# A GNN kernel on one core: the first pass over the nodes reordered, and the copy of the turned h1 rows moved to ScalarE

## The chip, the cores and the metric

One core of a Trainium2 chip runs the whole program. The metric is the device time of one execution in microseconds; lower is better. The core has five engines with queues of their own: TensorE (PE, matrix products and transposes, into PSUM banks), VectorE (DVE), ScalarE (ACT), GpSimd (POOL, here mostly the issue of indirect gathers), and SyncE (SP), whose queue issues most of the DMA. They meet only through semaphores.

## What is computed

Four graph layers on 50000 nodes with 128 features and 25000 edges, each followed by a residual sum and a layer norm: SAGE (two convolutions), a relational attention layer, a GCN layer and a GIN layer.

```python
x = _layernorm(x + SAGE(x, src, dst, Wl1, bl1, Wr1, Wl2, bl2, Wr2))   # h = relu(agg @ Wl + bl + h @ Wr), twice
x = _layernorm(x + GAT(x, W, att_src, att_dst, bias, rel_w, edge_type))
x = _layernorm(x + GCN(x, weight, bias))
x = _layernorm(x + GIN(x, edge_attr, ...))
```

For a node that receives no edge, every layer depends on its own row alone.

## The kernel before

The program runs in stages: preparation and index work, then `first_pass`, then one or more stages for each layer over the rows that have edges. Only `first_pass` is touched here. It streams two things side by side:

- stream "n": all nodes, as if none had an edge, 98 groups of 512 rows. A group is loaded (`load`), turned by TensorE (`turn_x`, into B[4]), copied by ScalarE (`copy_x`, XT), multiplied by wr1 (`mul_h1`, into B[6]), made H1T (`relu_h1`), multiplied by wr2 (`mul_h2`, B[6] again), made H2T (`relu_h2`) and added to XT (`add_y`, YT). H1T is also turned back into rows (`turn_h1`, into B[7]) and copied out (`take_h1`, H1R). YT goes through `mul_mix` (products with pair_mix, into B[2] and B[3]), whose halves give X1R and Y2 (`scale_x1`, `scale_y2`) with the spread sp1; then X2R, Y3 and X3R with the spreads sp2 and sp3. In the profile Y2 and Y3 both appear as dn_Y. H1R, X1R, X2R and X3R are stored to four tables (`store`).
- stream "e": the edges, 98 groups of 256. GpSimd gathers the source rows XS and the own rows XD from x. XS is turned (`turn_s`, into B[4]) and summed along equal destinations (`total`, AG); XD is turned (`turn_d`, into B[6]), copied (`copy_d`, XDT), multiplied (`mul_b`, B[1]) and given a bias (`add_bias`, BASE); AG is multiplied (`mul_a`, B[5]); `join` adds both into MIX, `relu_h` makes HR, `store_h` stores it. `keep` stores XD itself. Beside this, `rank` and `match` find positions of source nodes (`step` on GpSimd makes their input).

Every engine goes through a written list of pieces once per step. An entry names its stream, its lag and its piece: at step s, ("n", 2, f) does f for group s - 2. With the lags there are 103 steps. Buffers exist twice, so group g waits until group g - 2 has let go. An engine's list is the order of its work; nothing overtakes. `clear` on TensorE is the wait for those that read a bank, counted over the lag between the two pieces. The lists before are the lines in the diff below that begin with a minus sign, and for GpSimd:

```python
run(pool, ("e", 0, gather_src), ("e", 0, gather_own), ("e", 1, step))
```

`gather_src` waits until `turn_s` has read the buffer, `gather_own` until `turn_d` has and until `keep` of two groups before has landed. `feed_ends` (SP, one step ahead) waits for the gathers whose index buffer it refills.

Of the kernel before, what the change touches and what calls it, by code (L numbers as in the profile page):

```python
# [21 lines left out]
D = 128  # L22
# [90 lines left out]
def need(eng, sem, value):  # L113

    if not (isinstance(value, int) and value <= 0):
        eng.wait_ge(sem, value)
# [453 lines left out]
class Chain:  # L570
# [5 lines left out]
    def on(self, eng):  # L576
        def link(ins):
            self.count += 1
            ins.then_inc(self.sem, 1)
            eng.wait_ge(self.sem, self.count)  # L580
        return link
# [312 lines left out]
def first_pass(kit, k, x, src, x_own):  # L894
# [12 lines left out]
    with ExitStack() as ctx:  # L907
# [33 lines left out]
        def run(eng, *line):  # L941

            def body(at_n, at_e):
                for stream, lag, stage in line:
                    g = (at_n if stream == "n" else at_e)(lag)
                    if g is not None:
                        stage(*g)
            two_streams(eng, GD, GE, LAG, body)

        def gone(stored_sem, h, b):  # L950

            return (stored_sem[b], h * 16)

        with nc.Block() as block:
# [23 lines left out]
            @block.sync  # L978
            def _(sp):
                def load(g, h, b):  # L980
                    need(sp, xt_turned, g - 1)
                    sp.dma_start(X[b][:, :], rows(x, g)).then_inc(x_in[b], 16)

                def store(dram, buf, written, landed):
                    def stage(g, h, b):
                        sp.wait_ge(written, g + 1)
                        if isinstance(g, int) and g == GD - 1:

                            sp.wait_ge(landed[1 - b], 16 * ((g - 1) // 2 + 1))
                        sp.dma_start(rows(dram, g), buf[b][:, :]).then_inc(landed[b], 16)  # L990
                    return stage

                def feed_ends(g, h, b):
                    kit.hold("sp", sp, (src_arrived[b], h * 32), (own_arrived[b], h * 32))
                    sp.dma_start(ends[b][:, :, :], k.ends_i[:, bass.ds(g * 2, 2), :]).then_inc(ends_fed[b], 16)

                def load_asked(g, h, b):
                    need(sp, stepped, g - 1)
                    n = min(E2, k.E - g * E2) if isinstance(g, int) else E2
                    sp.dma_start(ASK[b][:, 0:n], src[bass.ds(g * E2, n)].rearrange("(a n) -> a n", a=1).to_broadcast(  # L1000
                        [k.NR, n])).then_inc(ask_in[b], 16)

                def keep(g, h, b):
                    kit.hold("sp", sp, (own_arrived[b], (h + 1) * 32))
                    sp.dma_start(pair_rows(x_own, g, 0), two(XD[b])).then_inc(kept[b], 16)

                def store_h(g, h, b):
                    sp.wait_ge(hr, g + 1)
                    sp.dma_start(pair_rows(k.tab[0], g, N), two(HR[b])).then_inc(stored[b], 16)

                feed_ends(0, 0, 0)
                run(sp, ("e", -1, feed_ends), ("n", 0, load), ("e", 0, load_asked), ("n", 3, store(k.tab[1], X1R, x1, x1_out)),
                    ("n", 4, store(k.tab[0], H1R, h1r, h1_out)), ("n", 4, store(k.tab[2], X2R, x2, x2_out)),
                    ("n", 5, store(k.tab[3], X3R, x3, x3_out)), ("e", 5, store_h), ("e", 1, keep))
                for s in (h1_out, x1_out, x2_out, x3_out):
                    for b in range(2):
                        sp.wait_ge(s[b], 16 * ((GD - b + 1) // 2))
                for s in (kept, stored):
                    for b in range(2):
                        sp.wait_ge(s[b], 16 * ((GE - b + 1) // 2))  # L1020

            @block.tensor
            def _(pe):
# [3 lines left out]
                def clear(g, lag, *users):  # L1027
                    for read, stream, its_lag, before in users:
                        value = g + (lag - its_lag + before)
                        need(pe, read, min(value, GD if stream == "n" else GE) if isinstance(g, int) else value)  # L1030
# [18 lines left out]

                def mul_h1(g, h, b):  # L1050
                    pe.wait_ge(xt, g + 1)
                    clear(g, 1, (xdt, "e", 1, 1), (h2t, "n", 1, 0))
                    nc.tensor.matmul(B[6][:, :], k.wr1[:, :], XT[b][:, :], start=True, stop=True).then_inc(h1_mul, 1)

                def mul_h2(g, h, b):
                    pe.wait_ge(h1t, g + 1)
                    clear(g, 1, (xdt, "e", 1, 1), (h2t, "n", 1, 0))
                    nc.tensor.matmul(B[6][:, :], k.wr2[:, :], H1T[b][:, :], start=True, stop=True).then_inc(h2_mul, 1)  # L1058

                def turn_e(bank, buf, done):  # L1060
                    for j in range(2):
                        last = nc.tensor.transpose(bank[:, j * T:(j + 1) * T], buf[:, j * T:(j + 1) * T], k.ident[:, :])  # L1062
                    last.then_inc(done, 1)
# [11 lines left out]

                def turn_d(g, h, b):
                    pe.wait_ge(own_arrived[b], (h + 1) * 32)
                    clear(g, 1, (h2t, "n", 1, 0), (xdt, "e", 1, 0))
                    turn_e(B[6], XD[b], d_turned)

                def mul_a(g, h, b):
                    pe.wait_ge(summed, g + 1)
                    clear(g, 2, (joined, "e", 2, 0))
                    mul_e(B[5], AG[b], k.wl1[:, :], a_mul)

                def mul_b(g, h, b):
# [4 lines left out]
                def rank(g, h, b):  # L1091
# [4 lines left out]
                                                k.rank_steps[:, :], start=True, stop=True)  # L1096
                    last.then_inc(ranked, 1)

                run(pe, ("e", 1, turn_d), ("n", 1, turn_x), ("n", 2, mul_mix), ("n", 2, turn_h1), ("e", 1, turn_s),
                    ("n", 1, mul_h1), ("e", 2, rank), ("n", 1, mul_h2), ("e", 1, mul_b), ("e", 2, mul_a))  # L1100

            @block.scalar
            def _(act):
                def on(dst, bank, ready, done, func, free, **more):
                    def stage(g, h, b):
                        for sem in free:
                            need(act, sem, g - 1)
                        act.wait_ge(ready, g + 1)
                        nc.scalar.activation(dst[b][:, :], bank[:, 0:dst[b].shape[1]], func, **more).then_inc(done, 1)  # L1109
                    return stage  # L1110

                def spread(sp, rows_ready, tile):
                    def stage(g, h, b):
                        act.wait_ge(rows_ready, g + 1)
                        sp.on_act(act, k.eps[:, 0:1], lambda j: tile(b, j), g, b)
                    return stage

                def tile_of(buf):
                    return lambda b, j: buf[b][:, j * D:(j + 1) * D]

                def relu_h(g, h, b):
                    need(act, *gone(stored, h, b))
                    act.wait_ge(joined, g + 1)
                    nc.scalar.activation(HR[b][:, :], MIX[b][:, :], ACT.Relu).then_inc(hr, 1)

                copy_x = on(XT, B[4], xt_turned, xt, ACT.Copy, [yt])
                relu_h1 = on(H1T, B[6], h1_mul, h1t, ACT.Relu, [h1_turned, h2_mul], bias=k.bl1_col[:, 0:1])
                relu_h2 = on(H2T, B[6], h2_mul, h2t, ACT.Relu, [yt], bias=k.bl2_col[:, 0:1])
                copy_d = on(XDT, B[6], d_turned, xdt, ACT.Copy, [b_mul])
                run(act, ("e", 4, relu_h), ("n", 4, spread(sp3, y3, tile_of(Y3))),  # L1130
                    ("n", 2, relu_h2), ("n", 3, spread(sp2, y2, tile_of(Y2))), ("e", 1, copy_d),
                    ("n", 1, copy_x),
                    ("n", 2, spread(sp1, mixed, lambda b, j: B[2 + j // 2][:, (j % 2) * 2 * D:(j % 2) * 2 * D + D])),
                    ("n", 1, relu_h1))

            @block.vector
            def _(dve):
                v = nc.vector

                def add_y(g, h, b):  # L1140
                    need(dve, mixed, g - 1)
                    dve.wait_ge(h2t, g + 1)
                    v.tensor_tensor(YT[b][:, :], H2T[b][:, :], XT[b][:, :], ALU.add).then_inc(yt, 1)  # L1143

                def take_h1(g, h, b):
                    need(dve, *gone(h1_out, h, b))
                    dve.wait_ge(h1_turned, g + 1)
                    v.tensor_copy(H1R[b][:, :], B[7][:, :]).then_inc(h1r, 1)

                def scale_x1(g, h, b):  # L1150
                    sp1.invert(dve, g, b)
# [58 lines left out]
                def match(g, h, b):  # L1210
# [7 lines left out]
                    v.tensor_copy(k.before[:, bass.ds(g * 2, 2)], B[0][:, SLOTS:2 * SLOTS + 2:SLOTS + 1]  # L1218
                                  ).then_inc(matched, 1)

                run(dve, ("e", 3, join), ("n", 2, add_y), ("n", 3, take_h1), ("n", 3, scale_x2),
                    ("n", 4, scale_x3), ("n", 3, add_y3), ("e", 1, total), ("n", 2, scale_x1),
                    ("e", 2, match), ("n", 2, scale_y2), ("e", 1, add_bias))

                n = [0]

# [1192 lines left out]
```

## Time and profile before

| | |
|---|---|
| median of 3 runs | 2921.2 us (2919.94 to 2923.8) |
| profiled execution | 2917.82 us, of which the span is 2916.1 us |
| VectorE busy over the span | 70% |
| TensorE busy | 79% |
| ScalarE busy | 62% |
| GpSimd busy | 60% |
| DMA moved | 463.77 MB, mean 159 GB/s |

The shares are means over stages with different limits. The first pass begins near 130 us and ends near 950 us, and has to be read by itself. Times in the profile are microseconds from the start of the span unless marked ns. The end of a TensorE instruction is modelled.

### The profile page before, as it was taken

The numbers are of one execution on the slowest core, as the hardware profiler recorded it, in microseconds if no ns is written. First come the engines' busy times: TensorE is split into PE (matmuls) and PEld (weight loads), VectorE is DVE, ScalarE is ACT, GpSimd is POOL, SyncE is SP. The second block draws the span as 40 slices with busy tenths as digits, with TensorE's granted clock in tenths as the row PEclk, the third lists the DMA queues.
The fourth block names the chain that finished last, engine by engine and source line by source line (L and its number), as shares of the span: only waits on it lengthen the run. The fifth ranks groups of instructions, "written<-read, shape, count | busy, mean of one in ns | idle before, by whom it ended". The sixth has DMA issues, their size and how long they took to land. (4 is left out here: it accounts for less than half of the span.)

```text
span 2916.1 us, 62630 instructions
## 1 busy us (share of the span) xinstructions
PE 2312.1 (79%) x12841; PEld 1726.7 (59%) x12927; DVE 2037.4 (70%) x5247; ACT 1797.5 (62%) x7028; POOL 1749.2 (60%) x1802
## 2 busy tenths in 40 slices
PE   1588888888887566499987879887888868887886
PEld 1266666666665566465555668886666645565554
DVE  6699999999999688779985625554887733333333
ACT  0378888888887466655545656675777733444443
POOL 1266666667674777577744412224666637777776
PEclk9599999999999898899999999998999978889898
DMA  1067777777776676555541237885666632222221
GB/s 34 21 212 238 240 240 241 241 241 239 239 239 225 168 203 193 167 138 141 148 110 59 73 115 223 228 227 165 196 203 202 205 77 71 68 72 67 69 71 53
DMA packets 586428, 463.77 MB, mean 159 GB/s; under 512 B 104785, under 2 KB 482760, under 8 KB 586330
## 3 DMA queue, kind: packets, MB, share of 16 engines
q1 hardware_dynamic: 541992, 375.11, 42.1%
q0 software_dynamic: 43904, 87.26, 11.5%
q10 hardware_dynamic: 462, 0.60, 0.1%
q8 instruction: 28, 0.46, 0.1%
q14 instruction: 42, 0.34, 0.0%
HBM read 233.76 MB, written 231.34 MB: 159 GB/s over the span
## 5 line engine op out<-in xcount | busy, mean ns | idle before, releaser
L962 POOL DMA_INDIRECT dn_XS<-x,dn_ends x196 | 195.2, 996 | 235.1 <-PE dn_bank L1062 146.9
L840 POOL DMA_INDIRECT gi_XS<-tab,gi_src_now x196 | 205.8, 1050 | 101.8 <-issue 58.3
L822 POOL DMA_INDIRECT gc_XS<-tab,gc_src_now x196 | 202.6, 1034 | 102.1 <-PE gc_bank L759 60.7
L962 POOL DMA_INDIRECT dn_XD<-x,dn_ends x196 | 222.7, 1136 | 59.8 <-issue 59.8
L2168 POOL DMA_INDIRECT out<-gi_OUT,gi_now x196 | 214.4, 1094 | 59.7 <-issue 56.4
L1041 PE MATMUL dn_bank<-pair_mix,dn_YT 128*128 128x256 f32 x784 | 194.1, 390 | 49.1 <-DVE dn_YT L1143 49.0
L877 ACT ACTIVATE dn_sp_square<-dn_Y 128x128 f32<-128x128 f32 x784 | 230.0, 296 | 1.6 <-DVE dn_Y L1164 1.3
L822 POOL DMA_INDIRECT ga_XS<-tab,ga_src_now x196 | 186.4, 951 | 65.1 <-issue 57.7
L822 POOL DMA_INDIRECT s_XS<-tab,s_src_now x196 | 191.2, 976 | 56.1 <-issue 43.4
L857 DVE TENSOR_TENSOR_SCAN gi_AG<-same,gi_AG,gi_MS 128x512 f32<-128x512 f32 (+1 forms) x48 | 61.7, 1285 | 201.7 <-ACT gi_MS L2265 201.7
L1041 PEld LDWEIGHTS dn_bank<-pair_mix,dn_YT 128*128 128x128 f32 x784 | 140.9, 189 | 86.1 <-issue 40.0
L877 ACT ACTIVATE dn_sp_square<-dn_bank 128x128 f32<-128x128 f32 x392 | 103.3, 278 | 117.4 <-PE dn_bank L1041 117.4
L1695 PE MATMUL ga_bank<-w_cat,ga_DFT 128*128 128x396 f32 x392 | 157.1, 525 | 5.4 <-DVE ga_Z L1774 5.0
L877 ACT ACTIVATE gi_sp_square<-gi_Y 128x128 f32<-128x128 f32 x196 | 58.1, 297 | 155.2 <-DVE gi_Y L2311 155.2
L877 ACT ACTIVATION_READ_ACCUMULATOR dn_sp_square<-dn_Y 128x1 f32 x784 | 147.9, 189 | 0.0
L1721 ACT ACTIVATE ga_part<-ga_bank,is_type 128x128 f32<-128x128 f32 x196 | 69.3, 364 | 109.7 <-PE ga_bank L1695 106.1
L973 POOL TENSOR_SCALAR dn_STEP<-dn_ASK,rank_from 112x256 f32<-112x256 int32 x98 | 127.0, 1296 | 7.0 <-PE dn_bank L1095 3.5
L1058 PE MATMUL dn_bank<-dn_H1T,wr 128*128 128x512 f32 x196 | 111.2, 650 | 10.2 <-ACT dn_H1T L1109 0.8
L1372 POOL TENSOR_TENSOR gbt_OUT<-gbt_Y,gbt_sp_rstd 128x256 f32<-128x256 f32 x49 | 32.8, 670 | 129.3 <-DVE gbt_sp_rstd L885 126.5
L1164 DVE SCALAR_TENSOR_TENSOR dn_Y<-dn_bank,dn_sp_rstd,bbar_row 128x128 f32<-128x128 f32 x392 | 109.3, 341 | 0.0
L857 DVE TENSOR_TENSOR_SCAN gb_AG<-same,gb_AG,gb_bank 128x512 f32<-128x512 f32 (+1 forms) x48 | 61.4, 1279 | 61.5 <-PE gb_bank L759 61.5
L759 PE MATMUL gi_bank<-ident,gi_XD 128*128 128x128 f32 x196 | 35.0, 307 | 87.0 <-DMA gi_XD<-tab 86.9
(426 smaller groups left out, 8009.2 us busy)
## 6 DMA issues: line engine op xcount, KB each, us to landing
dn_X<-x SPq DMA_DIRECT2D x98, 256.0 KB
tab<-dn_X1R SPq DMA_DIRECT2D x98, 256.0 KB, 3.3
tab<-dn_H1R SPq DMA_DIRECT2D x98, 256.0 KB, 3.4
tab<-dn_X2R SPq DMA_DIRECT2D x98, 256.0 KB, 3.8
tab<-dn_X3R SPq DMA_DIRECT2D x98, 256.0 KB, 3.9
x_own<-dn_XD SPq DMA_DIRECT2D x98, 128.0 KB
tab<-dn_HR SPq DMA_DIRECT2D x98, 128.0 KB
s_XD<-tab SPq DMA_DIRECT2D x49, 256.0 KB
```

The source lines that it names most:

```text
L822: pool.indirect_dma_start(self.bufs[b][:, j * T:(j + 1) * T], None, self.table, bass.IndirectOffsetOnAxis(ap=self.now[b][:, j:j + 1], axis ...
L840: pool.indirect_dma_start(self.bufs[b][:, j * T:(j + 1) * T], None, self.table, bass.IndirectOffsetOnAxis(ap=self.now[b][:, j:j + 1], axis ...
L857: kit.nc.vector.tensor_tensor_scan(out[b][:, :], k.same[:, bass.ds(g * W, W)], messages[b][:, :], 0.0 if first else out[1 - b][:, W - 1:W] ...
L877: last = nc.scalar.activation(self.square[:, j * D:(j + 1) * D], tile(j), ACT.Square, accum_out=self.sums[b][:, j:j + 1])
L962: pool.indirect_dma_start(buf[b][:, j * T:(j + 1) * T], None, x, bass.IndirectOffsetOnAxis(ap=ends[b][:, j, which:which + 1], axis=0)).the ...
L973: nc.gpsimd.tensor_scalar(STEP[b][:, :], ASK[b][:, :], k.rank_from[:, 0:1], None, ALU.is_gt).then_inc(stepped, 1)
L1041: last = nc.tensor.matmul(B[2 + j // 2][:, (j % 2) * 2 * D:(j % 2 + 1) * 2 * D], YT[b][:, j * T:(j + 1) * T], k.pair_mix[:, :], start=True ...
L1058: nc.tensor.matmul(B[6][:, :], k.wr2[:, :], H1T[b][:, :], start=True, stop=True).then_inc(h2_mul, 1)
L1164: last = v.scalar_tensor_tensor(Y2[b][:, j * D:(j + 1) * D], B[2 + j // 2][:, (j % 2) * 2 * D + D:(j % 2 + 1) * 2 * D], sp1.rstd[b][:, j:j ...
L1695: nc.tensor.matmul(B[3 + j][:, 0:R * D + RH], DFT[b][:, j * T:(j + 1) * T], k.w_cat[:, :], start=True, stop=True).then_inc(z_mul, 1)
L1721: nc.scalar.activation(PART[j][:, :], B[3 + j][:, 0:D], ACT.Copy, scale=k.is_type[:, bass.ds(back(g) * G + j, 1), 0]).then_inc(z0, 1)
L2168: pool.indirect_dma_start(out, bass.IndirectOffsetOnAxis(ap=now[b][:, j:j + 1], axis=0), OUT[b][:, j * T:(j + 1) * T], None, bounds_check= ...
```

## The change

Three things. `take_h1`, which copies the rows of h1 from B[7] in PSUM to H1R, goes from VectorE's list at lag 3 to ScalarE's list at lag 2, as an activation with Copy; the store of H1R on SP goes from lag 4 to lag 3. `turn_d` writes B[5] in place of B[6], which it now shares with `mul_a`; the waits of `mul_h1`, `mul_h2`, `turn_d` and `mul_a` follow. The lists of TensorE, ScalarE and VectorE are put in a new order, and on VectorE `scale_x1` and `scale_y2` go from lag 2 to lag 3.

```diff
--- before.py
+++ after.py
@@ -1010,7 +1010,7 @@
 
                 feed_ends(0, 0, 0)
                 run(sp, ("e", -1, feed_ends), ("n", 0, load), ("e", 0, load_asked), ("n", 3, store(k.tab[1], X1R, x1, x1_out)),
-                    ("n", 4, store(k.tab[0], H1R, h1r, h1_out)), ("n", 4, store(k.tab[2], X2R, x2, x2_out)),
+                    ("n", 3, store(k.tab[0], H1R, h1r, h1_out)), ("n", 4, store(k.tab[2], X2R, x2, x2_out)),
                     ("n", 5, store(k.tab[3], X3R, x3, x3_out)), ("e", 5, store_h), ("e", 1, keep))
                 for s in (h1_out, x1_out, x2_out, x3_out):
                     for b in range(2):
@@ -1049,12 +1049,12 @@
 
                 def mul_h1(g, h, b):
                     pe.wait_ge(xt, g + 1)
-                    clear(g, 1, (xdt, "e", 1, 1), (h2t, "n", 1, 0))
+                    clear(g, 1, (h2t, "n", 1, 0))
                     nc.tensor.matmul(B[6][:, :], k.wr1[:, :], XT[b][:, :], start=True, stop=True).then_inc(h1_mul, 1)
 
                 def mul_h2(g, h, b):
                     pe.wait_ge(h1t, g + 1)
-                    clear(g, 1, (xdt, "e", 1, 1), (h2t, "n", 1, 0))
+                    clear(g, 1, (h2t, "n", 1, 0))
                     nc.tensor.matmul(B[6][:, :], k.wr2[:, :], H1T[b][:, :], start=True, stop=True).then_inc(h2_mul, 1)
 
                 def turn_e(bank, buf, done):
@@ -1075,12 +1075,12 @@
 
                 def turn_d(g, h, b):
                     pe.wait_ge(own_arrived[b], (h + 1) * 32)
-                    clear(g, 1, (h2t, "n", 1, 0), (xdt, "e", 1, 0))
-                    turn_e(B[6], XD[b], d_turned)
+                    clear(g, 1, (joined, "e", 2, 0), (xdt, "e", 1, 0))
+                    turn_e(B[5], XD[b], d_turned)
 
                 def mul_a(g, h, b):
                     pe.wait_ge(summed, g + 1)
-                    clear(g, 2, (joined, "e", 2, 0))
+                    clear(g, 2, (xdt, "e", 1, 1), (joined, "e", 2, 0))
                     mul_e(B[5], AG[b], k.wl1[:, :], a_mul)
 
                 def mul_b(g, h, b):
@@ -1096,8 +1096,8 @@
                                                 k.rank_steps[:, :], start=True, stop=True)
                     last.then_inc(ranked, 1)
 
-                run(pe, ("e", 1, turn_d), ("n", 1, turn_x), ("n", 2, mul_mix), ("n", 2, turn_h1), ("e", 1, turn_s),
-                    ("n", 1, mul_h1), ("e", 2, rank), ("n", 1, mul_h2), ("e", 1, mul_b), ("e", 2, mul_a))
+                run(pe, ("n", 1, turn_x), ("n", 2, turn_h1), ("e", 2, rank), ("n", 1, mul_h1), ("e", 1, turn_s),
+                    ("n", 2, mul_mix), ("e", 1, turn_d), ("n", 1, mul_h2), ("e", 1, mul_b), ("e", 2, mul_a))
 
             @block.scalar
             def _(act):
@@ -1123,15 +1123,18 @@
                     act.wait_ge(joined, g + 1)
                     nc.scalar.activation(HR[b][:, :], MIX[b][:, :], ACT.Relu).then_inc(hr, 1)
 
+                def take_h1(g, h, b):
+                    need(act, *gone(h1_out, h, b))
+                    act.wait_ge(h1_turned, g + 1)
+                    nc.scalar.activation(H1R[b][:, :], B[7][:, :], ACT.Copy).then_inc(h1r, 1)
+
                 copy_x = on(XT, B[4], xt_turned, xt, ACT.Copy, [yt])
                 relu_h1 = on(H1T, B[6], h1_mul, h1t, ACT.Relu, [h1_turned, h2_mul], bias=k.bl1_col[:, 0:1])
                 relu_h2 = on(H2T, B[6], h2_mul, h2t, ACT.Relu, [yt], bias=k.bl2_col[:, 0:1])
-                copy_d = on(XDT, B[6], d_turned, xdt, ACT.Copy, [b_mul])
-                run(act, ("e", 4, relu_h), ("n", 4, spread(sp3, y3, tile_of(Y3))),
-                    ("n", 2, relu_h2), ("n", 3, spread(sp2, y2, tile_of(Y2))), ("e", 1, copy_d),
-                    ("n", 1, copy_x),
-                    ("n", 2, spread(sp1, mixed, lambda b, j: B[2 + j // 2][:, (j % 2) * 2 * D:(j % 2) * 2 * D + D])),
-                    ("n", 1, relu_h1))
+                copy_d = on(XDT, B[5], d_turned, xdt, ACT.Copy, [b_mul])
+                run(act, ("n", 2, relu_h2), ("n", 1, copy_x), ("n", 4, spread(sp3, y3, tile_of(Y3))),
+                    ("n", 1, relu_h1), ("n", 2, take_h1), ("e", 4, relu_h), ("n", 3, spread(sp2, y2, tile_of(Y2))), ("e", 1, copy_d),
+                    ("n", 2, spread(sp1, mixed, lambda b, j: B[2 + j // 2][:, (j % 2) * 2 * D:(j % 2) * 2 * D + D])))
 
             @block.vector
             def _(dve):
@@ -1141,11 +1144,6 @@
                     need(dve, mixed, g - 1)
                     dve.wait_ge(h2t, g + 1)
                     v.tensor_tensor(YT[b][:, :], H2T[b][:, :], XT[b][:, :], ALU.add).then_inc(yt, 1)
-
-                def take_h1(g, h, b):
-                    need(dve, *gone(h1_out, h, b))
-                    dve.wait_ge(h1_turned, g + 1)
-                    v.tensor_copy(H1R[b][:, :], B[7][:, :]).then_inc(h1r, 1)
 
                 def scale_x1(g, h, b):
                     sp1.invert(dve, g, b)
@@ -1218,9 +1216,8 @@
                     v.tensor_copy(k.before[:, bass.ds(g * 2, 2)], B[0][:, SLOTS:2 * SLOTS + 2:SLOTS + 1]
                                   ).then_inc(matched, 1)
 
-                run(dve, ("e", 3, join), ("n", 2, add_y), ("n", 3, take_h1), ("n", 3, scale_x2),
-                    ("n", 4, scale_x3), ("n", 3, add_y3), ("e", 1, total), ("n", 2, scale_x1),
-                    ("e", 2, match), ("n", 2, scale_y2), ("e", 1, add_bias))
+                run(dve, ("n", 3, scale_x1), ("n", 3, scale_y2), ("n", 2, add_y), ("e", 3, join), ("e", 1, total), ("n", 4, scale_x3), ("e", 2, match), ("n", 3, scale_x2), ("n", 3, add_y3),
+                    ("e", 1, add_bias))
 
                 n = [0]
```

## Rows read from the trace of the kernel before

**Rows 1.** running total by line: count, ns min/median/max, first and last start

```profile
L1191 DVE TENSOR_TENSOR_SCAN dn_AG<-same,dn_AG,dn_bank x97: 745/747/748, 150.8 to 932.0; 128x256 f32<-128x256 f32 x88, 128x256 f32<-128x256 bf16 x9
```

**Rows 2.** busy time by stretch: each engine, granted clock, DMA share, GB/s

```profile
400.00:600.00 200.00, 175.23 (x884) 126.77 (x884) 190.79 (x563) 163.82 (x781) 137.70 (x123) 1.00 0.75 240
```

**Rows 3.** groups of instructions, 400 to 900 us: busy, mean ns, idle before

```profile
L1191 DVE TENSOR_TENSOR_SCAN dn_AG<-same,dn_AG,dn_bank 128x256 f32<-128x256 f32 x61 | 45.5, 747 | 9.0 <-PE dn_bank L1062 6.9
L877 ACT ACTIVATE dn_sp_square<-dn_bank 128x128 f32<-128x128 f32 x247 | 65.1, 278 | 75.6 <-PE dn_bank L1041 75.6
```

**Rows 4.** VectorE in order of time, start of the pass, then one step

```profile
156.58 0.69 DVE L1173 TENSOR_TENSOR dn_X2R<-dn_Y,dn_sp_rstd 128x512 f32<-128x512 f32 x1
157.31 0.69 DVE L1179 TENSOR_TENSOR dn_Y<-dn_X2R,b_row 128x512 f32<-128x512 f32 x1
...
608.31 0.45 DVE L1215 SCALAR_TENSOR_TENSOR dn_HIT<-dn_bank,src_f,slot_f 128x224 f32<-128x224 f32 x1
...
609.13 1.12 DVE L1164 SCALAR_TENSOR_TENSOR dn_Y<-dn_bank,dn_sp_rstd,bbar_row 128x128 f32<-128x128 f32 x4
610.16 0.41 DVE L1198 TENSOR_TENSOR dn_BASE<-dn_bank,bl_row 128x256 f32<-128x256 f32 x1
...
611.01 0.68 DVE L1143 TENSOR_TENSOR dn_YT<-dn_H2T,dn_XT 128x512 f32<-128x512 f32 x1
611.61 0.68 DVE L1148 COPY dn_H1R<-dn_bank 128x512 f32<-128x512 f32 x1
612.21 0.16 DVE L885 RECIPROCAL dn_sp_rstd<-dn_sp_std 128x4 f32<-128x4 f32 x1
612.41 0.69 DVE L1173 TENSOR_TENSOR dn_X2R<-dn_Y,dn_sp_rstd 128x512 f32<-128x512 f32 x1
613.02 0.17 DVE L885 RECIPROCAL dn_sp_rstd<-dn_sp_std 128x4 f32<-128x4 f32 x1
...
614.65 0.75 DVE L1191 TENSOR_TENSOR_SCAN dn_AG<-same,dn_AG,dn_bank 128x256 f32<-128x256 f32 x1
615.32 0.15 DVE L885 RECIPROCAL dn_sp_rstd<-dn_sp_std 128x4 f32<-128x4 f32 x1
...
616.28 0.45 DVE L1215 SCALAR_TENSOR_TENSOR dn_HIT<-dn_bank,src_f,slot_f 128x224 f32<-128x224 f32 x1
```

**Rows 5.** ScalarE in order of time, the same step

```profile
612.12 0.59 ACT L1109 ACTIVATE dn_XT<-dn_bank 128x512 f32<-128x512 f32 x1
613.77 0.28 ACT L877 ACTIVATE dn_sp_square<-dn_bank 128x128 f32<-128x128 f32 x1 [1.06 <-PE dn_bank L1041]
```

**Rows 6.** TensorE in order of time, the same step

```profile
611.74 1.99 PE L1041 MATMUL dn_bank<-pair_mix,dn_YT 128*128 128x256 f32 x8 [0.33 <-DVE dn_YT L1143]
...
614.01 0.38 PE L1062 MATMUL dn_bank<-ident,dn_XS 128*128 128x128 f32 x2
```

**Rows 7.** issues of the SP queue in order of time

```profile
607.28 0.50 SPq L995 DMA_DIRECT2D dn_ends<-ends_i  x1
...
609.16 0.37 SPq L990 DMA_DIRECT2D tab<-dn_X1R  x1
...
612.61 0.81 SPq L1005 DMA_DIRECT2D x_own<-dn_XD  x1
615.47 0.50 SPq L995 DMA_DIRECT2D dn_ends<-ends_i  x1
```

**Rows 8.** GpSimd in order of time, the gathers of XD

```profile
609.93 0.96 POOL L962 DMA_INDIRECT dn_XD<-x,dn_ends  x1 [0.30 <-issue]
611.19 1.32 POOL L962 DMA_INDIRECT dn_XD<-x,dn_ends  x1 [0.30 <-issue]
```

**Rows 9.** DMA issues: count, size, median us from issue to landing

```profile
tab<-dn_X1R SPq DMA_DIRECT2D x98, 256.0 KB, 3.3
...
tab<-dn_X3R SPq DMA_DIRECT2D x98, 256.0 KB, 3.9
```

**Rows 10.** DMA rate, 400 to 420 us, 40 bins of 0.5 us

```profile
GB/s 402 397 389 373 371 345 192 6 0 62 201 246 262 111 307 410 373 328 389 406 353 345 113 0 0 3 136 270 301 145 203 350 397 356 357 414 391 330 186 65
```

## The prediction, made before the changed kernel ran

> **What bounds the kernel now.** I read the page first. Its chain of what ended last lies wholly in the last stage, so it says nothing of the first pass, which is all that the diff touches. The running totals of the first pass start at 150.8 and 932.0 us, 96 steps apart [rows 1]: (932.0 - 150.8) / 96 = 8.137 us a step. A change of 0.1 us in a step is worth 9.6 us.
>
> Then the busy time by stretch. In 200 us, VectorE is busy 190.8, ScalarE 163.8, TensorE 175.2 at a granted clock of 1.00, GpSimd 137.7, and the DMA share is 0.75 [rows 2]. Per step of 8.137 us that is 7.76, 6.67, 7.13 and 5.60 us; the reader is to see that VectorE has 0.37 us left, ScalarE 1.47, TensorE 1.01.
>
> Then who waits. ScalarE's only real wait is 75.6 us in 500 for the pair_mix product; VectorE's is 9.0 us before the running total, 6.9 of it for TensorE's turn of XS [rows 3]. With 61.4 steps in 500 us these are 1.23 and 0.15 us a step.
>
> Last, one step of VectorE in order of time [rows 4]. It is back to back, but it is also one half of a closed chain. YT starts at 611.01; pair_mix starts on TensorE at 611.74 and its first square on ScalarE at 613.77 [rows 5, 6]; sp1's reciprocal starts at 615.32 and the next YT must wait for X1R, match, Y2, BASE and MIX. From YT to that reciprocal 4.31 us pass, which VectorE fills with the H1R copy, X2R, X3R, Y3 and the total; the total itself waits for turn_s, which TensorE does after pair_mix, from 614.01 [rows 6]. So both VectorE's sum and the chain through TensorE and ScalarE hold the step. Taking the copy off VectorE alone would free 0.60 us in the half that waits for the chain anyway. So the gain has to come from copy and order together.
>
> **The change, part by part.** *take_h1 leaves VectorE.* The copy starts at 611.61 and the reciprocal behind it at 612.21: 0.60 us a step, though the copy's own row has 0.68, because neighbours overlap by 0.08 [rows 4]. I take 0.60. In a sentence that the sum does not need: the Trainium skill, "VectorE: DVE Perf Modes", section "The DRAIN you can't avoid", has the next operation start only once the pipe is empty, which would free 0.68 a step and 7.7 us more in all; the rows show YT ending at 611.69 and the copy starting at 611.61, so the trace does not agree and I stay at 0.60.
>
> *VectorE's wait at the total.* turn_s moves ahead of pair_mix and no longer waits for it. The 0.15 us of idle goes, and with it the lost overlap of about 0.06: 8.137 - 0.15 - 0.06 = 7.93 us is what VectorE needs without waits.
>
> *New neighbours on VectorE.* Today X3R stands between X2R and Y3, which reads X2R. After, Y3 is right behind it. At the start of the pass the trace shows that pair: 156.58 to 157.31, 0.73 us, against 0.61 for X2R with another behind it (612.41 to 613.02) [rows 4]. Cost 0.12. The three reciprocals keep their gaps of some 0.2. VectorE after: 7.93 - 0.60 + 0.12 = 7.45 us.
>
> *take_h1 on ScalarE.* The nearest row is XT, a copy of the same shape out of PSUM: 0.59 us [rows 5]. Bounds: 0.49 if it overlaps both neighbours as the VectorE copy does (0.59 less 0.1), 0.68, what VectorE's copy of the same tile takes [rows 4]. ScalarE then needs 6.67 + 0.59 = 7.26 us, at most 7.35. It is hidden as long as this stays below 7.45; there is 0.1 to 0.3 us of cover, and without it each 0.1 is 9.6 us.
>
> *The chain after the change.* scale_x1 and scale_y2 go to lag 3 and come first, add_y third. X1R takes 615.32 to 616.28 = 0.96 us, Y2 1.03 (609.13 to 610.16), then YT to pair_mix 0.73, pair_mix to the first square 2.03, square to the reciprocal 1.55 [rows 4, 5, 6]: 0.96 + 1.03 + 0.73 + 2.03 + 1.55 = 6.3 us. Match, BASE and MIX, 0.82 + 0.85, are out of it. It stops binding.
>
> *TensorE's order.* An estimate, laid out by hand from the gaps of [rows 4 to 6] and TensorE's 7.13 us in all, with step 7.45 and X1R at 0: pair_mix starts at 2.7 to 2.9, turn_d ends by 5.1, copy_d can start at 5.25 on ScalarE, mul_b and mul_a end by 6.9, the next turn_x and turn_h1 by 0.3 of the next step, rank by 1.2, mul_h1 by 2.1, turn_s by 2.4. The total starts at 3.1, so it has 0.5 us to spare; relu_h1 has about 0.15. TensorE's 7.13 us is under 7.45 (its ends are modelled, so this is a ceiling). XD's turn now uses B[5]: it waits for join (3.1) while it isn't due before 4.7, so nothing; B[6] loses a user, so mul_h1 and mul_h2 lose a wait that did not bind.
>
> *SP's queue.* The X1R store now stands in the step in which scale_x1 runs, and H1R, X2R, X3R, HR, keep and the next feed_ends are behind it. It waits for X1R at about 1.1, and the queue needs 609.16 to 612.61, 3.45 us, until keep is issued [rows 7]. The H1R store one lag earlier is needed, since the copy comes a lag earlier: stored at 1.7, landed 3.3 us later by X1R's row [rows 9], and the buffer is wanted a step later at 2.8. So no stall there. X2R, X3R and HR were written a step before.
>
> *The gather ring.* keep must land before XD's gather overwrites the buffer, that gather must arrive before feed_ends two steps on, and keep is behind it in the queue. keep to landing has no row; above nothing and up to X3R's 3.9, and as it is half their size and behind them all I take X1R's 3.3 [rows 9]; GpSimd starts 0.3 later; two XD gathers 609.93 to 612.51 = 2.58 [rows 8]; to feed_ends at 615.47, 2.96; feed_ends to keep 607.28 to 612.61 = 5.33 [rows 7]. Together 14.5 us in two steps: 7.24 a step, under 7.45. GpSimd's own work is 5.60 and three gaps of 0.3, 6.5 us [rows 2, 8].
>
> **The sum.** The largest of 7.45 (VectorE), 7.26 (ScalarE), 7.24 (ring), 7.13 (TensorE) and 6.5 is VectorE's. 8.137 - 7.45 = 0.687 us, times 96 = 66 us. Ends of the pass and later stages: nothing, as their chains keep their length. The profiled execution took 2917.8 (span 2916.1), so 2851.8; the median shown is 3.4 above the profiled one, so 2855. Four resources within 0.3 us of each other are likelier to add than to save: 7.25 to 7.65 a step, 2836 to 2875, is this case's own range.
>
> **The rivals.**
> 1. *The gather ring binds.* It has 14.9 us at 7.45 and uses 14.5, so 0.4 us more does it. For it: two landings lie in it, and the DMA engines already run at 345 to 402 GB/s in bursts, with idle bins between [rows 10]; the same bytes in less time leave less idle. Against: the early store of H1R and the waiting X1R spread the burst. With 0.55 us more on each landing it is 15.6 / 2 = 7.8 a step: 0.34 x 96 = 32 us, 2889. In a sentence of its own: the Trainium skill, "DMA: Bandwidth & Descriptors", section "Latency and other measured facts", has HBM access slower at high load, which would push this way; no row here prices it.
> 2. *ScalarE and TensorE hand over too tightly.* copy_x waits turn_x, mul_h1 waits copy_x, relu_h1 waits mul_h1, and behind relu_h1 stand the copy of H1, HR, sp2 and copy_d, for which mul_b waits. With 0.5 us of waits on ScalarE: 7.76 a step, 36 us, 2885. For: margin 0.15. Against: ScalarE can run ahead elsewhere.
> 3. *The DMA rate is the limit*, and the step stays at 8.14: 2921. Against: a share of 0.75 and bins at 0 GB/s [rows 2, 10].
> 4. *Slower: the ring grows past today's step.* Place: XD's gather, held by keep, held in SP's queue by the store that now waits for X1R. It decides from 16.3 us for two steps, 1.8 above my sum; with 3 us more it is 8.75 a step, +59 us, 2980. Against: the rate could only fall at that step length, and a lower rate gives no cause for longer landings.
>
> **How the numbers follow.** Forecast case 0.66; rival 1 0.12; rival 2 0.11; rival 3 0.05; rival 4 0.06. Rivals 1 and 2 are faster too, and a part of rival 3: faster by over 0.2% 0.90, within 0.2% (what this measurement can tell from no change) 0.04, slower 0.06. The range of 8 in 10 goes from 2836 (7.25) to 2890 (rivals 1 and 2); outside lie rivals 3 and 4 and the tails of the rest.
>
> **What would show it.** Right: running totals some 7.45 us apart; VectorE over 95% busy with no wait for TensorE's turn_s; X2R to Y3 0.73; ScalarE's copy of H1 0.6; pair_mix waiting for YT; feed_ends still waiting for XD. Wrong: GpSimd idle before XD with keep named (rival 1), ScalarE idle before relu_h1 or copy_d and VectorE before BASE or X2R (rival 2), no idle bins in DMA (rival 3).

## The result, and the profile after

The changed kernel took 2832.38 us (median of 4, 2830.37 to 2834.72) against 2920.57 for the kernel before on the same chip: ratio 0.970, interval 0.9688 to 0.9712, 88 us less. The forecast was 2855 with a range of 2836 to 2890: the direction was right, the gain a third larger than forecast (88 against 66), and the time 3.6 us below the range. The same kernel run later on two other occasions gave 2837.05 against 2919.5 (0.9717, 0.9704 to 0.9730) and 2838.61 against 2918.82 (0.9726, 0.9704 to 0.9748), 82 and 80 us less; both times lie just inside the range.

The profiled execution has a span of 2831.1 us, 85.0 less. First the running total by line (count, min/median/max ns, first and last start), which answers to [rows 1], and the busy time in the same stretch as [rows 2]:

```profile
L1189 DVE TENSOR_TENSOR_SCAN dn_AG<-same,dn_AG,dn_bank x97: 731/739/747, 145.3 to 853.7; 128x256 f32<-128x256 f32 x88, 128x256 f32<-128x256 bf16 x9
...
400.00:600.00 200.00, 182.68 (x978) 138.66 (x977) 191.53 (x597) 192.09 (x892) 140.64 (x137) 1.00 0.82 263
```

(853.7 - 145.3) / 96 = 7.379 us a step, where [rows 1] gave 8.137; 7.45 was forecast. VectorE is busy 95.8% of the time, ScalarE now 96.0% (81.9% before), TensorE 91.3%. The DMA share rose from 0.75 to 0.82. Two of the waits that [rows 3] had are gone or nearly so (400 to 900 us; 9.0 and 75.6 us of idle time before):

```profile
L1189 DVE TENSOR_TENSOR_SCAN dn_AG<-same,dn_AG,dn_bank 128x256 f32<-128x256 f32 x59 | 43.6, 738 | 0.0
L877 ACT ACTIVATE dn_sp_square<-dn_bank 128x128 f32<-128x128 f32 x252 | 65.7, 282 | 2.5 <-PE dn_bank L1041 2.5
```

Where the 85.0 us are, from the same two profiles: (932.0 - 150.8) - (853.7 - 145.3) = 72.8 in the 96 steps; 150.8 - 145.3 = 5.5 ahead of the second running total; the rest, 6.7, after the last one. These 6.7 are 2.0 more for the end of the pass (its last X3R starts 17.3 us after the last running total before, 19.3 after), 6.5 less in the last stage, and some 2 less in stages between that the change does not touch. I come back to the last stage.

VectorE over one step (start, duration, operation), to be held against [rows 4]:

```profile
607.37 0.16 DVE L885 RECIPROCAL dn_sp_rstd<-dn_sp_std 128x4 f32<-128x4 f32 x1
...
608.34 1.12 DVE L1162 SCALAR_TENSOR_TENSOR dn_Y<-dn_bank,dn_sp_rstd,bbar_row 128x128 f32<-128x128 f32 x4
609.37 0.68 DVE L1146 TENSOR_TENSOR dn_YT<-dn_H2T,dn_XT 128x512 f32<-128x512 f32 x1
609.97 0.61 DVE L1204 SCALAR_TENSOR_TENSOR dn_MIX<-dn_bank,rdeg,dn_BASE 128x128 f32<-128x128 f32 x2
610.49 0.74 DVE L1189 TENSOR_TENSOR_SCAN dn_AG<-same,dn_AG,dn_bank 128x256 f32<-128x256 f32 x1
...
611.34 0.69 DVE L1182 TENSOR_TENSOR dn_X3R<-dn_Y,dn_sp_rstd 128x512 f32<-128x512 f32 x1
611.94 0.45 DVE L1213 SCALAR_TENSOR_TENSOR dn_HIT<-dn_bank,src_f,slot_f 128x224 f32<-128x224 f32 x1
...
612.96 0.69 DVE L1171 TENSOR_TENSOR dn_X2R<-dn_Y,dn_sp_rstd 128x512 f32<-128x512 f32 x1
613.76 0.69 DVE L1177 TENSOR_TENSOR dn_Y<-dn_X2R,b_row 128x512 f32<-128x512 f32 x1
614.37 0.42 DVE L1196 TENSOR_TENSOR dn_BASE<-dn_bank,bl_row 128x256 f32<-128x256 f32 x1
614.70 0.17 DVE L885 RECIPROCAL dn_sp_rstd<-dn_sp_std 128x4 f32<-128x4 f32 x1
```

From reciprocal to reciprocal it is 7.33 us, back to back, with no wait for another engine. YT to MIX is 0.60, MIX to the total 0.52. X2R to Y3, which waits for X2R, is 0.80, more than the 0.73 taken from the start of the pass.

ScalarE and TensorE in the same step:

```profile
609.10 0.69 ACT L1109 ACTIVATE dn_H1T<-dn_bank,bl_col 128x512 f32<-128x512 f32 x1
609.68 0.59 ACT L1129 ACTIVATE dn_H1R<-dn_bank 128x512 f32<-128x512 f32 x1
610.16 0.42 ACT L1124 ACTIVATE dn_HR<-dn_MIX 128x256 f32<-128x256 f32 x1
```

```profile
608.82 0.38 PE L1062 MATMUL dn_bank<-ident,dn_XS 128*128 128x128 f32 x2
610.11 1.99 PE L1041 MATMUL dn_bank<-pair_mix,dn_YT 128*128 128x256 f32 x8 [0.92 <-DVE dn_YT L1146]
```

The copy takes 0.59 us on ScalarE and its successor starts 0.48 after it. The turn of XS stands 1.3 us ahead of pair_mix, and TensorE's wait is the one for YT. On GpSimd the gathers of XD wait for keep to land, which they did not before (its row on the page; the last part is what ended the idle time ahead of it):

```profile
L962 POOL DMA_INDIRECT dn_XD<-x,dn_ends x196 | 192.6, 983 | 156.5 <-DMA x_own<-dn_XD 106.9
```

### The profile page after: what moved, and what is told of

Its sections match the earlier page's. It is cut to its first block and busy times, and to the rows that moved or that the text cites. A ratio compares the mean times of both kernels' runs of the same rounds, so it can differ in the third digit from the quotient of the medians.

```text
span 2831.1 us, 62629 instructions
## 1 busy us (share of the span) xinstructions
PE 2274.0 (80%) x12841; PEld 1721.1 (61%) x12927; DVE 1969.9 (70%) x5149; ACT 1836.3 (65%) x7126; POOL 1706.6 (60%) x1802
## 5 line engine op out<-in xcount | busy, mean ns | idle before, releaser
L962 POOL DMA_INDIRECT dn_XD<-x,dn_ends x196 | 192.6, 983 | 156.5 <-DMA x_own<-dn_XD 106.9
L962 POOL DMA_INDIRECT dn_XS<-x,dn_ends x196 | 203.4, 1038 | 98.5 <-DMA dn_ends<-ends_i 52.0
L2165 POOL DMA_INDIRECT out<-gi_OUT,gi_now x196 | 207.2, 1057 | 59.7 <-issue 59.1
L973 POOL TENSOR_SCALAR dn_STEP<-dn_ASK,rank_from 112x256 f32<-112x256 int32 x98 | 115.8, 1182 | 3.8
L1053 PE MATMUL dn_bank<-dn_XT,wr 128*128 128x512 f32 x196 | 105.8, 621 | 0.7 <-ACT dn_XT L1109 0.7
L759 PE MATMUL s_bank<-ident,s_XS 128*128 128x128 f32 x196 | 34.8, 304 | 87.4 <-DMA s_XS<-tab,s_src_now 87.3
```

The source lines that it names most:

```text
L962: pool.indirect_dma_start(buf[b][:, j * T:(j + 1) * T], None, x, bass.IndirectOffsetOnAxis(ap=ends[b][:, j, which:which + 1], axis=0)).the ...
L973: nc.gpsimd.tensor_scalar(STEP[b][:, :], ASK[b][:, :], k.rank_from[:, 0:1], None, ALU.is_gt).then_inc(stepped, 1)
L2165: pool.indirect_dma_start(out, bass.IndirectOffsetOnAxis(ap=now[b][:, j:j + 1], axis=0), OUT[b][:, j * T:(j + 1) * T], None, bounds_check= ...
```

## The experiments

**The two halves of the change, apart.** order_only puts the copy back on VectorE, now behind add_y at lag 2, and keeps the rest, the turn of XD in B[5] included; copy_only takes the kernel before and moves only the copy. The cuts show the entries of the lists alone; the piece itself moves with them.

```diff
 order_only, against the changed kernel
-  act: ("n", 2, take_h1),
+  dve: ("n", 2, add_y), ("n", 2, take_h1), ("e", 3, join)
 copy_only, against the kernel before
-  dve: ("n", 3, take_h1),
+  act: ("n", 4, spread(sp3, ...)), ("n", 3, take_h1), ("n", 2, relu_h2)
```

> The changed kernel with the copy of h1 back on VectorE, behind add_y at lag 2; all lists else in the new order. If VectorE's own sum sets the step (7.38 us measured after the change), it gets 0.60 us back: 7.98 us a step, +58 us on 2832, so 2890. If the new order alone brought the gain because it opened the chain through pair_mix, it stays at 2832 to 2840.

> The kernel before with only the copy of h1 on ScalarE, lag 3 as it was, orders as before. If the chain YT, pair_mix, sp1 squares, reciprocal, X1R, match, Y2, BASE, MIX, YT holds the step, it stays at 7.98 to 8.1 us: 2905 to 2921, and VectorE shows the freed 0.60 us as waits for ScalarE's root of sp1 or for turn_s. If VectorE's sum alone set the step, 0.60 us a step goes: about 2863.

Against the kernel before, order_only has 2889.96 us, ratio 0.9900 (0.9879 to 0.9921), and copy_only 2920.36, ratio 1.0006 (0.9995 to 1.0016). The running totals of both, first order_only:

```profile
L1189 DVE TENSOR_TENSOR_SCAN dn_AG<-same,dn_AG,dn_bank x97: 727/733/748, 143.8 to 905.5; 128x256 f32<-128x256 f32 x88, 128x256 f32<-128x256 bf16 x9
```

```profile
L1191 DVE TENSOR_TENSOR_SCAN dn_AG<-same,dn_AG,dn_bank x97: 732/739/749, 151.1 to 940.8; 128x256 f32<-128x256 f32 x88, 128x256 f32<-128x256 bf16 x9
```

These are 7.93 and 8.23 us a step. In copy_only VectorE waits where it did not before, and ScalarE still waits (engine, line, for whom, us in 400, times, longest):

```profile
DVE dn_sp_rstd L885 <- ACT dn_sp_std L880: 31.2, 49, 0.8
```

```profile
ACT dn_sp_square L877 <- PE dn_bank L1041: 39.3, 49, 0.9
```

So the copy was worth nothing by itself: what it left free on VectorE became a wait for sp1's root, 0.64 us each time, as the closed chain asks. The order without the copy was worth 0.20 us a step, and with the chain open the copy is then worth 7.93 - 7.38 = 0.55, against 0.60 by its row. What the turn of XD in B[5] and the new lags do in these 0.20 us, apart from the order of the lists, no run separates. 8.23 is above the 7.98 to 8.1 expected of copy_only; the copy also stood ahead of relu_h2, on which YT waits, but that was not tried apart.

**The adjacency, and the ring.** y3_apart puts add_bias between scale_x2 and add_y3; keep_early puts keep right behind feed_ends; both does both.

```diff
 y3_apart
-  dve: ("n", 3, scale_x2), ("n", 3, add_y3), ("e", 1, add_bias)
+  dve: ("n", 3, scale_x2), ("e", 1, add_bias), ("n", 3, add_y3)
 keep_early
-  sp: ("e", -1, feed_ends), ("n", 0, load), ..., ("e", 5, store_h), ("e", 1, keep)
+  sp: ("e", -1, feed_ends), ("e", 1, keep), ("n", 0, load), ..., ("e", 5, store_h)
```

> The changed kernel with add_bias between scale_x2 and add_y3. If VectorE's sum still sets the step and the adjacency costs 0.12 us: 7.26 us a step, 11 us less, about 2821. If ScalarE (busy 96%) or the ring of keep and the gathers of XD holds the step at 7.38 by now, no change: 2832.

> The changed kernel with keep right behind feed_ends in SP's list, so that it lands some 4 us earlier. GpSimd's waits for x_own before XD (106.9 us in the pass) go. If the ring does not set the step, the time stays within 3 us of 2832. If it does, in part of the steps at least, 5 to 20 us go.

> The changed kernel with both: add_bias between scale_x2 and add_y3, and keep right behind feed_ends. Alone they brought the step from 7.38 to 7.29 and to 7.32 us. If they take away different things (the adjacency of X2R and Y3; GpSimd's operation beside them), the step is 7.25 to 7.27: 6 us less than the better of the two in the profile, 10 to 13 less than the changed kernel on the same chip. If ScalarE holds the step by now (its own sum is some 7.2), it stays at 7.29.

> The changed kernel once more, on the same chip as the one above, to compare the two there. Step 7.38 to 7.40; last stage anywhere from 545 to 556 us.

The ratios are against the kernel before. y3_apart has 2825.55 us (0.9686, 0.9669 to 0.9704); keep_early 2828.09 (0.9699, 0.9680 to 0.9718); both 2824.38 (0.9675, 0.9655 to 0.9695), and beside it on the same chip the changed kernel (pair_with_both) 2838.61. Running totals of y3_apart, keep_early and both:

```profile
L1189 DVE TENSOR_TENSOR_SCAN dn_AG<-same,dn_AG,dn_bank x97: 730/735/748, 144.8 to 844.5; 128x256 f32<-128x256 f32 x88, 128x256 f32<-128x256 bf16 x9
```

```profile
L1189 DVE TENSOR_TENSOR_SCAN dn_AG<-same,dn_AG,dn_bank x97: 730/734/746, 145.9 to 848.9; 128x256 f32<-128x256 f32 x88, 128x256 f32<-128x256 bf16 x9
```

```profile
L1189 DVE TENSOR_TENSOR_SCAN dn_AG<-same,dn_AG,dn_bank x97: 730/734/747, 147.1 to 844.6; 128x256 f32<-128x256 f32 x88, 128x256 f32<-128x256 bf16 x9
```

These are 7.29, 7.32 and 7.27 us a step. The changed kernel itself has 7.38, 7.40 and 7.41 in its three profiles (the last, pair_with_both, is 0.01 above what was expected of it), so 0.06 us is twice the scatter and 0.02 is within it. The intervals of both ratios include the 0.970 of the changed kernel, so the gains of y3_apart and keep_early rest on the steps. VectorE of y3_apart around the swap, and TensorE's products of XDT (mul_b), for which BASE waits:

```profile
612.36 0.69 DVE L1171 TENSOR_TENSOR dn_X2R<-dn_Y,dn_sp_rstd 128x512 f32<-128x512 f32 x1
613.10 0.42 DVE L1196 TENSOR_TENSOR dn_BASE<-dn_bank,bl_row 128x256 f32<-128x256 f32 x1
613.44 0.68 DVE L1177 TENSOR_TENSOR dn_Y<-dn_X2R,b_row 128x512 f32<-128x512 f32 x1
```

```profile
612.42 0.65 PE L1067 MATMUL dn_bank<-wr,dn_XDT 128*128 128x128 f32 x4
```

X2R to its successor is 0.74 and not 0.61, so of the 0.80 only 0.06 went. That is no cost of the adjacency that remained: in its new place BASE starts 0.03 us after mul_b ends (612.42 + 0.65 = 613.07, an end that is modelled). In the run with both edits BASE starts 0.03 to 0.05 us behind that end in every step from 400 to 840 us (in y3_apart in 48 of 60 steps, and later only in the rest); in the changed kernel it is 0.73 or more. Behind BASE, Y3 starts after 0.34, as the reciprocal did. So the swap gave back the whole adjacency, 0.80 - 0.61 = 0.19, and paid 0.13 of it as a wait for TensorE. In all 0.09 us a step went where 0.12 was expected; the other 0.03 of the 0.09 are GpSimd's step, which no longer lengthens Y3 (next experiment).

In keep_early no gather of XD waits for keep from 400 to 800 us, yet only 0.06 us a step go, and 0.05 of them go through the operation of the next experiment: GpSimd's step moved beside Y2, where neither slows the other. So the ring did not set the step. both has the 7.25 to 7.27 us a step that was expected of it, and is faster than the changed kernel by 14 us in medians of one chip (10 to 13 expected). It was also expected to have 6 us less in the profile than the better of the two, and has not: the spans are 2822.5 and 2822.6 (y3_apart). The 0.02 us a step and the 1 us in medians by which it leads y3_apart are within the scatter. With VectorE 96.7% and ScalarE 97.1% busy, little is left to gain by order alone.

**GpSimd's step beside VectorE.** short_step_old is the kernel before with that operation done on 8 of 256 columns (STEP is cleared once ahead of the pass); the search for the source places is left out, and src itself is taken.

```diff
-  nc.gpsimd.tensor_scalar(STEP[b][:, :], ASK[b][:, :], k.rank_from[:, 0:1], ...
+  nc.gpsimd.tensor_scalar(STEP[b][:, 0:8], ASK[b][:, 0:8], k.rank_from[:, 0:1], ...
```

> The kernel before, with GpSimd's step done on 8 of 256 columns; the places of the source nodes are then not searched (they are taken from src itself), the rest is as before. If X3R takes 0.76 us there because it runs beside that operation, it takes 0.69 here. The time of a step should still stay at 8.0 to 8.14, since the chain through pair_mix holds it: 2905 to 2921. If X3R is slower for another reason it stays at 0.76.

2920.38 us, ratio 0.9998 (0.9986 to 1.0010). Groups of VectorE from 400 us on (busy us, mean ns, idle before), X3R in the kernel before, then X3R and the total in short_step_old:

```profile
L1184 DVE TENSOR_TENSOR dn_X3R<-dn_Y,dn_sp_rstd 128x512 f32<-128x512 f32 x62 | 47.0, 757 | 2.1
```

```profile
L1195 DVE TENSOR_TENSOR_SCAN dn_AG<-same,dn_AG,dn_bank 128x256 f32<-128x256 f32 x61 | 45.6, 747 | 13.0 <-PE dn_bank L1066 8.9
...
L1188 DVE TENSOR_TENSOR dn_X3R<-dn_Y,dn_sp_rstd 128x512 f32<-128x512 f32 x61 | 42.2, 692 | 2.1
```

X3R falls from 757 to 692 ns, and the idle time before the total grows from 9.0 [rows 3] to 13.0: the 0.065 us won on VectorE was lost to the chain, 8.14 us a step as before. In the changed kernel X3R is 0.69 without any such edit, because it no longer stands beside that operation.

**The start of the pass, and the kernel once more.** start_waits makes only the first turn of X wait for the first gather of XD; again is the changed kernel unaltered.

```diff
 start_waits, in turn_x
+  if isinstance(g, int) and g == 0:
+      pe.wait_ge(own_arrived[0], 32)
```

> The changed kernel, but TensorE's very first turn of X also waits for the first gather of XD, as it did when turn_d stood first in its list. If that wait is what the new list saved at the start, the second running total starts near 150.8 us again and not at 145.3, and the step stays 7.38: +5 us, 2837. If the start was shorter for another reason, 145 stays.

> The changed kernel once more, unaltered. In the first two profiles the last stage (the GIN layer) lasted 551.4 us before and 544.9 after, though nothing in it changed. If that is scatter from one execution to the next, this profile shows another length there, anywhere from 545 to 556 as in the runs so far, with the same step of 7.38 us in the first pass. If the change really shortened it, it is 545 again.

start_waits took 2838.42 us beside again at 2837.05. TensorE's first product of the pass in the kernel before, the changed kernel and start_waits:

```profile
138.56 0.69 PE L1062 MATMUL dn_bank<-ident,dn_XD 128*128 128x128 f32 x2 [11.65 <-DMA dn_XD<-x,dn_ends]
```

```profile
133.91 1.12 PE L759 MATMUL dn_bank<-ident,dn_X 128*128 128x128 f32 x4 [7.28 <-DMA dn_X<-x]
```

```profile
137.55 1.08 PE L759 MATMUL dn_bank<-ident,dn_X 128*128 128x128 f32 x4 [11.80 <-DMA dn_XD<-x,dn_ends]
```

The first running total of the pass, in the same three:

```profile
L1191 DVE TENSOR_TENSOR_SCAN dn_AG<-same,dn_bank x1: 687/687/687, 141.6 to 141.6; 128x256 f32<-128x256 bf16 x1
```

```profile
L1189 DVE TENSOR_TENSOR_SCAN dn_AG<-same,dn_bank x1: 686/686/686, 138.3 to 138.3; 128x256 f32<-128x256 bf16 x1
```

```profile
L1191 DVE TENSOR_TENSOR_SCAN dn_AG<-same,dn_bank x1: 687/687/687, 141.9 to 141.9; 128x256 f32<-128x256 bf16 x1
```

The wait accounts for the whole 3.3 us by which the first running total came earlier. The other 2.2 of the 5.5 us lie between the first and the second (9.2 us before, 7.0 after, 6.1 in start_waits) and come from elsewhere in the order. The second starts at 148.0 in start_waits, between 145.3 and 150.8, where 150.8 was expected; the expectation was half wrong. In the other two profiles of the changed kernel it starts at 146.2 and 145.8. The medians do not separate the two kernels. The last stage begins where TensorE first adds XS (rows: first and last start), in the kernel before, the changed kernel and again:

```profile
L2227 PE MATMUL gi_bank<-ident,gi_XS x392: 275/377/583, 2364.7 to 2887.2; 128*128 128x128 f32 x196
```

```profile
L2224 PE MATMUL gi_bank<-ident,gi_XS x392: 274/376/583, 2286.2 to 2802.2; 128*128 128x128 f32 x196
```

```profile
L2224 PE MATMUL gi_bank<-ident,gi_XS x392: 275/377/582, 2286.8 to 2809.7; 128*128 128x128 f32 x196
```

To the ends of their spans (2916.1, 2831.1, 2838.6) these are 551.4, 544.9 and 551.8 us. In pair_with_both it is 549.0. The same kernel has both lengths: 6.5 us of the first profile's gain lie within the scatter of a stage that the change does not touch.

**The store of H1R.** h1_store_late undoes that one part.

```diff
-  sp: ("n", 3, store(k.tab[0], H1R, h1r, h1_out))
+  sp: ("n", 4, store(k.tab[0], H1R, h1r, h1_out))
```

> The changed kernel with the store of H1R back at lag 4. My reading has the buffer stored at 1.7 us of a step, landed some 3.3 later, and then wanted at 2.8 of that same step: ScalarE waits for the landing, 1.5 to 2.2 us a step, so 2975 to 3045. If the store has landed by then, 2832.

It took 2972.52 us, ratio 1.0185 (1.0167 to 1.0204) against the kernel before, just under the expected 2975 to 3045. That is 1.42 us a step more than in the changed kernel, from these two rows (running total; ScalarE's wait in 400 us):

```profile
L1189 DVE TENSOR_TENSOR_SCAN dn_AG<-same,dn_AG,dn_bank x97: 730/740/748, 145.9 to 990.2; 128x256 f32<-128x256 f32 x88, 128x256 f32<-128x256 bf16 x9
```

```profile
ACT dn_H1R L1129 <- DMA tab<-dn_H1R: 66.6, 46, 2.0
```

## Why the prediction was right or wrong

- *What bounds the kernel, and that the copy alone would gain nothing*: right, and shown by copy_only (1.0006).
- *0.60 for the copy on VectorE*: 0.55 by order_only. The Trainium skill, "VectorE: DVE Perf Modes", section "The DRAIN you can't avoid", has the next operation start only once the pipe is empty, and adds that one that is not held starts earlier. The first half alone gives the 0.68 of the prediction, which is further off; the rows, with their 0.08 us of overlap, agree with the second.
- *The wait at the total*: gone, no idle time in its group.
- *VectorE's sum after, 7.45 us*: the right mechanism, but a term of the sum that failed in size: it measures 7.38. Four terms, by rows. From the reciprocal ahead of X3R to X3R's successor it fell from 0.89 (604.88 to 605.77 in the step before the one shown) to 0.80, since GpSimd's operation no longer lies beside X3R (short_step_old shows 0.065 of it in the row itself): -0.09. A gap of 0.18 between BASE and MIX, which the kernel before had in every second step (601.83 to 602.35, against 610.16 to 610.50), is gone now that BASE and MIX stand apart: -0.09 a step. The adjacency of X2R and Y3 costs 0.80 - 0.61 = 0.19 and not 0.12: +0.07. GpSimd's operation now lengthens X2R or Y3 in 23 of 59 steps: +0.04. Together -0.07 us, 7 us in the pass. Two more changes cancel in the means from 400 to 840 us: the reciprocal ahead of X1R to X1R grew from 0.24 to 0.30, X1R to its successor fell from 0.73 to 0.67. I had counted the row of X3R as X3R's own cost.
- *0.59 on ScalarE, hidden*: right. The row is 0.59 and, with the overlap, 0.48 of the step; ScalarE was busy 96.0% of 7.38, which is 7.09 us where 7.26 was forecast, so the cover was 0.29 us and not 0.19.
- *The chain of 6.3 us*: not binding, as said; TensorE waits for YT and hardly anyone for pair_mix (ScalarE 2.5 us in 500). Its length was not measured.
- *SP's queue and the H1R store*: right that the early store is needed; without it 1.42 us a step are lost (h1_store_late).
- *The gather ring, 7.24 under 7.45*: it shows as 107 us of GpSimd's waits, the sign that was named for rival 1, but it did not set the step (keep_early). None of the four rivals set the time.
- *"Ends of the pass and later stages: nothing, as their chains keep their length"*: this is the step that failed most, and the main reason why the time left the range. The term was put at nothing and measured 12.2 us: 5.5 at the start, 3.3 of them because TensorE's list no longer begins with a wait for the gather of XD, and 6.7 after the last running total. The start was a real effect of the new order that I put at nothing without looking at it; the last stage's 6.5 us were scatter, that is, luck.
- *The range*: its low end, 2836, stood at 7.25 us a step with nothing for the ends, and the 7.38 measured is well inside 7.25 to 7.65. The forecast for the profiled execution was 2851.8 and it took 2832.8, 19.0 less: 6.8 from the step (96 x 0.07), 5.5 from the start, 6.7 from after the last running total. With any one of the three as forecast the time would have been in the range. The rest of the distance to 2855 comes from the medians: I added 3.4 us because the median before lay that far above its profiled execution, and after the change it lay 0.4 below. The two later medians, 2837 and 2839, with a last stage of 552 and 549 us, are in line with this.

## What to carry to other kernels

Before costing an operation's removal, follow the step around the other engines as well: where it is also a closed chain, as here, moving work off the engine bought nothing until the order had opened the chain, and then 0.55 of its 0.60 us. When two entries are swapped to part a pair, see what the one that moves forward waits for: here it ran into TensorE and gave two thirds of the gain back. When a list is reordered, price the rows by what they stand beside, too; X3R's row was 10% longer than its twins of the same shape, and a neighbour was the cause. And a list that begins with a wait for a slow transfer pays for it once per pass, here 3.3 us.

## What the runs showed of the hardware

VectorE's X2R, X3R and Y3, with two inputs in SBUF, and GpSimd's step, which reads SBUF, slow each other. Apart they take 0.69 and 0.94 us. GpSimd's step on average from 400 to 900 us, in the kernel before, where it lies beside X2R and X3R, and in keep_early, where it lies beside Y2, which has an input in PSUM:

```profile
L973 POOL TENSOR_SCALAR dn_STEP<-dn_ASK,rank_from 112x256 f32<-112x256 int32 x62 | 83.1, 1341 | 2.2
```

```profile
L973 POOL TENSOR_SCALAR dn_STEP<-dn_ASK,rank_from 112x256 f32<-112x256 int32 x62 | 59.0, 951 | 2.9 <-DMA dn_ASK<-src 0.5
```

Two steps of the changed kernel, GpSimd first:

```profile
597.96 1.47 POOL L973 TENSOR_SCALAR dn_STEP<-dn_ASK,rank_from 112x256 f32<-112x256 int32 x1
605.27 0.95 POOL L973 TENSOR_SCALAR dn_STEP<-dn_ASK,rank_from 112x256 f32<-112x256 int32 x1
```

```profile
598.02 0.69 DVE L1171 TENSOR_TENSOR dn_X2R<-dn_Y,dn_sp_rstd 128x512 f32<-128x512 f32 x1
...
605.36 0.95 DVE L1171 TENSOR_TENSOR dn_X2R<-dn_Y,dn_sp_rstd 128x512 f32<-128x512 f32 x1
```

When GpSimd was 0.06 us ahead, it took 1.47 and VectorE nothing extra; when it was 0.09 ahead, VectorE took 0.95 and GpSimd nothing extra. The Trainium skill, "SBUF — State Buffer", section "SBUF: two separate sides", has such pairs share one port pair as an exclusive lock: whoever starts first keeps it for the whole instruction, and the other fully blocks. In these two steps the trace agrees that one pays and the other does not, but GpSimd started first in both, and in the first it was the one that paid. The one that paid lost 0.53 or 0.26 us, less than the 0.69 or 0.94 of the other, and in the kernel before both pay: GpSimd's step takes 1.34 us there and X3R 0.76. A block for a whole instruction does not give these numbers.
